# ScalarE in place of VectorE multiplies the first layer's centred rows by the normalisation's factor, and the orders up to the second product are changed

## What was changed

`FIRST_NORMS_BY_ACT` goes from 0 to 4, so the product of centred rows and factor for the four groups of the first layer is made by ScalarE's `normalize_act`, which has one instruction for each tile of 64 columns and the factor as its scale, and the four calls of `layer_norm_dve(dve, 0, g, 3)` are gone. The lists of all four engines are put into another order up to the second product. The work in them is otherwise the same. The cut part of the diff reorders the exponentials, the splits, the turned maxima and the first product.

```diff
--- before
+++ after
@@ -320,7 +320,7 @@
         SECOND_BY_DVE = [tuple(range(8)), (0, 1, 2, 3, 4, 5, 6, 7, 9, 11, 13, 15), (0, 1, 2, 3, 4, 5, 6, 7, 9, 11, 13, 15)]
         HIDDEN_BY_ACT = tuple(range(1, UNITS, 2))
         MAX_BY_DVE = (2, 3)
-        FIRST_NORMS_BY_ACT = 0
+        FIRST_NORMS_BY_ACT = 4
 
         def second_by_dve(al, u):
             return u in SECOND_BY_DVE[al]
@@ -485,10 +485,10 @@
             bounds_pool(pool)
             masks_pool(pool, 0, 8, 16)
             length_norm_pool(pool, 0)
+            split_rows(pool, 0)
             length_norm_pool(pool, 1)
-            split_rows(pool, 0)
+            split_rows(pool, 1)
             length_norm_pool(pool, 2)
-            split_rows(pool, 1)
             split_rows(pool, 2)
             length_norm_pool(pool, 3)
             split_rows(pool, 3)
@@ -798,34 +798,38 @@
             first_scales_act(act)
             spread_act(act, 0, 2)
             spread_act(act, 0, 3)
-            signs_act(act, 0, 1, 5)
+            signs_act(act, 0, 1, 16)
+            exp_act(act, 0, 0)
             hide_act(act, 1)
-            signs_act(act, 0, 5, 16)
             hide_act(act, 3)
-            exp_act(act, 0, 0)
             hide_act(act, 5)
             exp_act(act, 0, 1)
             hide_act(act, 7)
             hide_act(act, 9)
+            normalize_act(act, 0, 0)
             turned_act(act, turn_at("h", 0), 0)
             hide_act(act, 11)
             hide_act(act, 13)
+            turned_act(act, turn_at("h", 1), 1)
             hide_act(act, 15)
+            stack_act(act, 0)
+            normalize_act(act, 0, 1)
             exp_act(act, 0, 2)
-            turned_act(act, turn_at("h", 1), 1)
-            stack_act(act, 0)
+            max_act(act, 0)
+            max_act(act, 1)
+            stack_act(act, 1)
             turned_act(act, turn_at("h", 2), 2)
-            max_act(act, 0)
-            stack_act(act, 1)
-            max_act(act, 1)
+            normalize_act(act, 0, 2)
+            max_act(act, 2)
             exp_act(act, 0, 3)
-            for n in range(2, 7):
+            for n in range(3, 7):
                 max_act(act, n)
             stack_act(act, 2)
-            max_act(act, 7)
-            max_act(act, 8)
+            for n in range(7, 10):
+                max_act(act, n)
             turned_act(act, turn_at("h", 3), 3)
-            for n in range(9, 16):
+            normalize_act(act, 0, 3)
+            for n in range(10, 16):
                 max_act(act, n)
             stack_act(act, 3)
             for n in range(16, 28):
...
@@ -1363,169 +1379,167 @@
             second_dve(dve, 0, 0, 1)
             values_in_pieces(dve, 0, 0, 1)
             values_in_pieces(dve, 0, 1, 0)
-            last_piece(dve, 0, 0)
             values_in_pieces(dve, 0, 2, 0)
             values_in_pieces(dve, 0, 3, 0)
+            last_piece(dve, 0, 0)
             values_in_pieces(dve, 0, 1, 1)
-            masks_dve(dve, 0, 1, 2)
+            masks_dve(dve, 0, 1, 3)
+            second_dve(dve, 0, 1, 3)
+            values_in_pieces(dve, 0, 2, 1)
+            values_in_pieces(dve, 0, 3, 1)
             last_piece(dve, 0, 1)
-            second_dve(dve, 0, 1, 2)
-            masks_dve(dve, 0, 2, 3)
-            values_in_pieces(dve, 0, 2, 1)
-            second_dve(dve, 0, 2, 3)
             last_piece(dve, 0, 2)
-            values_in_pieces(dve, 0, 3, 1)
-            masks_dve(dve, 0, 3, 4)
             last_piece(dve, 0, 3)
+            masks_dve(dve, 0, 3, 5)
             second_dve(dve, 0, 3, 4)
+            masks_dve(dve, 0, 5, 6)
+            second_dve(dve, 0, 4, 6)
+            masks_dve(dve, 0, 6, 7)
             later_weights_dve(dve)
-            masks_dve(dve, 0, 4, 5)
-            hide_dve(dve, 0)
-            second_dve(dve, 0, 4, 5)
-            bounds_dve(dve)
-            masks_dve(dve, 0, 5, 6)
-            hide_dve(dve, 2)
-            second_dve(dve, 0, 5, 6)
-            masks_dve(dve, 0, 6, 7)
-            hide_dve(dve, 4)
             second_dve(dve, 0, 6, 7)
             masks_dve(dve, 0, 7, 8)
+            bounds_dve(dve)
+            second_dve(dve, 0, 7, 8)
+            hide_dve(dve, 0)
+            masks_dve(dve, 0, 8, 9)
+            hide_dve(dve, 2)
+            pair_dve(dve, 0, 0)
+            hide_dve(dve, 4)
+            masks_dve(dve, 0, 9, 10)
             hide_dve(dve, 6)
-            second_dve(dve, 0, 7, 8)
-            masks_dve(dve, 0, 8, 9)
-            pair_dve(dve, 0, 0)
-            masks_dve(dve, 0, 9, 10)
+            masks_dve(dve, 0, 10, 11)
+            hide_dve(dve, 8)
+            masks_dve(dve, 0, 11, 12)
+            hide_dve(dve, 10)
             pair_dve(dve, 0, 1)
-            hide_dve(dve, 8)
+            masks_dve(dve, 0, 12, 13)
+            pair_dve(dve, 0, 2)
             rows_dve(dve, 0, 0)
-            masks_dve(dve, 0, 10, 12)
-            pair_dve(dve, 0, 2)
+            masks_dve(dve, 0, 13, 14)
             residual_dve(dve, 0, 0, 0)
-            masks_dve(dve, 0, 12, 13)
-            hide_dve(dve, 10)
+            hide_dve(dve, 12)
+            residual_dve(dve, 0, 0, 1)
+            masks_dve(dve, 0, 14, 15)
             pair_dve(dve, 0, 3)
-            masks_dve(dve, 0, 13, 14)
+            masks_dve(dve, 0, 15, 16)
             rows_dve(dve, 0, 1)
-            masks_dve(dve, 0, 14, 15)
-            hide_dve(dve, 12)
+            statistics_dve(dve, 0, 0)
             residual_dve(dve, 0, 1, 0)
-            masks_dve(dve, 0, 15, 16)
+            layer_norm_dve(dve, 0, 0, 2)
+            residual_dve(dve, 0, 1, 1)
             hide_dve(dve, 14)
-            residual_dve(dve, 0, 0, 1)
-            statistics_dve(dve, 0, 0)
-            residual_dve(dve, 0, 1, 1)
-            layer_norm_dve(dve, 0, 0, 2)
+            unit_rows_dve(dve, 0)
             statistics_dve(dve, 0, 1)
+            layer_norm_dve(dve, 0, 1, 2)
+            scaled_keys_dve(dve, 0)
+            keys_dve(dve, 0)
+            unit_rows_dve(dve, 1)
             pair_dve(dve, 0, 4)
-            unit_rows_dve(dve, 0)
-            layer_norm_dve(dve, 0, 0, 3)
             pair_dve(dve, 0, 5)
-            scaled_keys_dve(dve, 0)
+            scaled_keys_dve(dve, 1)
             rows_dve(dve, 0, 2)
-            keys_dve(dve, 0)
+            pair_dve(dve, 0, 6)
             residual_dve(dve, 0, 2, 0)
-            layer_norm_dve(dve, 0, 1, 2)
+            keys_dve(dve, 1)
             residual_dve(dve, 0, 2, 1)
-            layer_norm_dve(dve, 0, 1, 3)
             statistics_dve(dve, 0, 2)
-            unit_rows_dve(dve, 1)
+            max_dve(dve, 1)
             layer_norm_dve(dve, 0, 2, 2)
-            scaled_keys_dve(dve, 1)
-            keys_dve(dve, 1)
-            pair_dve(dve, 0, 6)
             pair_dve(dve, 0, 7)
+            unit_rows_dve(dve, 2)
+            rows_dve(dve, 0, 3)
             scaled_keys_dve(dve, 2)
-            rows_dve(dve, 0, 3)
+            residual_dve(dve, 0, 3, 0)
             keys_dve(dve, 2)
-            residual_dve(dve, 0, 3, 0)
-            max_dve(dve, 1)
             residual_dve(dve, 0, 3, 1)
-            unit_rows_dve(dve, 2)
             max_dve(dve, 3)
             statistics_dve(dve, 0, 3)
             max_dve(dve, 4)
             layer_norm_dve(dve, 0, 3, 2)
             max_dve(dve, 5)
+            unit_rows_dve(dve, 3)
             max_dve(dve, 6)
-            unit_rows_dve(dve, 3)
             max_dve(dve, 7)
-            layer_norm_dve(dve, 0, 2, 3)
             max_dve(dve, 9)
             scaled_keys_dve(dve, 3)
             max_dve(dve, 10)
             keys_dve(dve, 3)
-            max_dve(dve, 11)
-            layer_norm_dve(dve, 0, 3, 3)
-            for n in range(12, 20):
+            for n in range(11, 20):
                 max_dve(dve, n)
             join_max_dve(dve, 0)
...
@@ -1921,134 +1935,144 @@
             row_pe(pe, 3)
             later_wa_pe(pe)
             stay_warm_pe(pe, 7)
-            unit_pe(pe, 0, (1, 0, 2), 0)
-            unit_pe(pe, 0, (0, 2, 1), 1)
-            unit_pe(pe, 0, (1, 0, 2), 2)
-            unit_pe(pe, 0, (1, 0), 3)
+            unit_pe(pe, 0, (1, 2, 0), 0)
+            unit_pe(pe, 0, (2, 0, 1), 1)
+            unit_pe(pe, 0, (1, 2, 0), 2)
+            unit_pe(pe, 0, (0, 2), 3)
+            for jp in range(4, 6):
+                unit_pe(pe, 0, (2,), jp)
+            unit_pe(pe, 0, (0,), 4)
             wnorm_pe(pe)
-            for jp in range(3, 5):
-                unit_pe(pe, 0, (2,), jp)
-            unit_pe(pe, 0, (0, 1), 4)
-            unit_pe(pe, 0, (0, 2), 5)
-            unit_pe(pe, 0, (0,), 6)
-            unit_pe(pe, 0, (1,), 5)
-            unit_pe(pe, 0, (0,), 7)
-            for jp in range(6, 8):
+            for jp in range(5, 8):
+                unit_pe(pe, 0, (0,), jp)
+            unit_pe(pe, 0, (2,), 6)
+            for jp in range(3, 7):
                 unit_pe(pe, 0, (1,), jp)
             for jp in range(0, 4):
                 unit_pe(pe, 0, (3,), jp)
```

(232 more changed lines are left out.)

21 lines of the change are left out of this document (3 added, 18 removed).

## The computation

```python
def _L0_gnn_ref(inputs, adj, W, a):          # layers 2 and 3 have the same form
    Wh = inputs @ W
    e = (Wh @ a_src)[:, None] + (Wh @ a_dst)[None, :]
    e = jnp.where(e > 0, e, ALPHA * e)
    scores = jnp.where(adj > 0, e, NEG_BIG)
    return jax.nn.elu(jax.nn.softmax(scores, axis=1) @ Wh)

def _L1_gnn_ref(h, adj, w_k, w_q):
    h = h - h.mean(axis=-1, keepdims=True)
    h = h / jnp.maximum(jnp.linalg.norm(h, axis=-1, keepdims=True), EPS)
    scores = (h @ w_k) @ (h @ w_q).T / jnp.sqrt(jnp.float32(EMB))
    a = adj.astype(jnp.float32) * softmax(scores)
    a = a / a.sum(axis=-1, keepdims=True)
    result = a
    a = a @ a; result = result + a / 2
    a = a @ a; result = result + a / 6
    return result @ h

def _layernorm(x, eps=1e-05):
    return (x - mean(x)) / jnp.sqrt(var(x) + eps)

x = _layernorm(x + _L0_gnn_ref(x, adj, L0_gnn_W, L0_gnn_a))
x = _layernorm(x + _L1_gnn_ref(x, adj, L1_gnn_w_k, L1_gnn_w_q))
x = _layernorm(x + _L2_gnn_ref(x, adj, L2_gnn_W, L2_gnn_a))
x = _layernorm(x + _L3_gnn_ref(x, adj, L3_gnn_W, L3_gnn_a))
```

## The kernel as it stood

| | before |
|---|---|
| median of 3 runs | 360.03 us (359.98 to 360.18) |
| the profiled execution's own time | 359.99 us |
| its span in the trace | 357.8 us |
| PE busy (share of the span) | 340.2 us (95%) |
| DVE (VectorE) busy | 277.7 us (78%) |
| ACT (ScalarE) busy | 229.2 us (64%) |
| POOL (GpSimd) busy | 84.5 us (24%) |
| chain that ended last, by engine | PE 40%, DVE 23%, ACT 14%, DMA 9%, issue 7%, POOL 5% |

### One profiled run, no edit

The page is one execution under the profiler, slowest core; times in us unless marked ns, Lnnn a source line. Parts: engine busy times, 40 slices in busy tenths (PEclk is TensorE's granted clock), DMA queues, the critical chain, the costliest instruction groups (busy, mean ns, idle before and its releaser), DMA issues.

```text
span 357.8 us, 9800 instructions
## 1 busy us (share of the span) xinstructions
PE 340.2 (95%) x4065; PEld 296.4 (83%) x4065; DVE 277.7 (78%) x677; ACT 229.2 (64%) x286; POOL 84.5 (24%) x106
## 2 busy tenths in 40 slices
PE   8899989989999999999999999999999999999991
PEld 5688989744446677689999999999999999899991
DVE  2997999898999999994533322358979979979995
ACT  3999996599999989760000000027999849899530
POOL 8415457462220000000000000122103433213332
PEclk9999999999999999999999999999999999999997
DMA  8999930000000000000000000000000000000000
GB/s 143 105 150 106 107 31 0 3 1 2 0 3 0 2 2 3 0 4 2 3 2 2 4 2 2 2 4 2 0 3 2 2 3 2 1 2 2 2 31 29
DMA packets 5835, 6.81 MB, mean 19 GB/s; under 512 B 416, under 2 KB 5280, under 8 KB 5792
## 3 DMA queue, kind: packets, MB, share of 16 engines
q0 software_dynamic: 4352, 4.20, 12.7%
q1 hardware_dynamic: 1296, 1.73, 1.5%
q10 hardware_dynamic: 144, 0.26, 0.2%
HBM read 18.24 MB, written 0.52 MB: 52 GB/s over the span
## 4 chain that ended last, share of the span: by engine, by line
PE 40%; DVE 23%; ACT 14%; DMA 9%; issue 7%; POOL 5%; POOLq 0%; ACTq 0%; DVEq 0%
PE psum L1893 23%; DMA adj<-adj_t 9%; ACT prob L576 8%; DVE prob L1028 5%; PE psum L1901 4%; PE psum L1902 4%; PE psum L1869 4%; PE psum L1669 3%; POOL adj L482 3%; DVE prob L1132 2%; DVE prob L1114 2%; DVE y L1171 2%; ACT prob L675 2%; DVE stats L874 1%; DVE prob L1149 1%
## 5 line engine op out<-in xcount | busy, mean ns | idle before, releaser
L1669 PE MATMUL psum<-prob 128*128 128x195 bf16 x1536 | 141.3, 249 | 4.2 <-DVE prob L1132 2.0
L1669 PEld LDWEIGHTS psum<-prob 128*128 128x128 fp8e4 x1536 | 134.4, 96 | 8.0 <-DVE prob L1132 3.2
L576 ACT ACTIVATE prob<-r_row,sd 128x1024 int8<-128x1024 f32 x96 | 101.6, 1141 | 0.2
L1893 PE MATMUL psum<-val,prob 128*128 128x128 f16 x1536 | 87.3, 218 | 0.0
L1893 PEld LDWEIGHTS psum<-val,prob 128*128 128x128 f16 x1536 | 86.6, 97 | 0.1
L528 ACT ACTIVATE xT<-psum 128x256 f32<-128x256 f32 x12 | 4.5, 377 | 81.0 <-PE psum L1567 76.0
L1901 PE MATMUL psum<-adj,hide 128*128 128x512 fp8e4 x128 | 48.6, 379 | 2.0 <-ACT r_row L662 1.4
L1902 PE MATMUL psum<-r_row 72*128 72x512 bf16 (+1 forms) x128 | 48.6, 380 | 0.0
L428 POOL TENSOR_SCALAR v<-mv 128x4 f32<-128x4 f32 (+1 forms) x13 | 5.5, 421 | 167.1 <-DVE mv L881 167.1
L932 DVE TENSOR_REDUCE e<-psum 128x256 f32<-128x512 f32 x12 | 8.3, 691 | 43.6 <-PE psum L1893 43.6
L1114 DVE TENSOR_TENSOR prob<-prob,adj 128x512 int32<-128x512 int32 x48 | 34.0, 713 | 7.9 <-ACT prob L576 4.7
(11 more groups left out here) (126 smaller groups left out, 367.2 us busy)
## 6 DMA issues: line engine op xcount, KB each, us to landing
adj<-adj_t POOLq DMA_DIRECT2D x16, 256.0 KB, 22.7
x<-x_rows SPq DMA_DIRECT2D x1, 512.0 KB, 8.1
out_rows<-x SPq DMA_DIRECT2D x3, 128.0 KB, 1.8
wts<-weights SPq DMA_DIRECT2D x1, 278.0 KB, 4.3
xT<-x_turned ACTq DMA_DIRECT2D x1, 256.0 KB, 3.3
xT<-x_turned SPq DMA_DIRECT2D x1, 256.0 KB, 3.5
wts<-weights SPq DMA_DIRECT2D x1, 131.0 KB, 3.1
out_rows<-x SPq DMA_DIRECT2D x2, 64.0 KB, 1.7
```

Source lines behind the costliest of these rows:

```text
L576: act.activation(signs[:, gs, jt, :], r_row[:, gs, :], ACT.Sign, bias=sd[:, al, jt, 1:2]).then_inc(signs_ready, 1)
L1669: last = pe.matmul(pair_sums(n)[:, t, m, :], mask[m][:, g, jt, i * PART:(i + 1) * PART], upper[al][:, jt, m].rearrange("p k f -> p (k f)") ...
L1893: last = pe.matmul(product_sums(k, q), prob16[:, g, jt, a, q * PART:(q + 1) * PART], val16[:, (n + 1) % 2, jt, 0:HALF], start=(q == 0 and ...
```

## Timing with the edit

The edit hardly moved the run time (+0.42%).

| | before | changed |
|---|---|---|
| median of 6 runs each | 359.89 us (359.58 to 360.18) | 361.36 us (361.13 to 361.92) |
| ratio to before, 95% interval | | 1.0042 (1.0031 to 1.0052) |
| span of the profiled execution | 357.8 us | 359.3 us |
| VectorE busy | 277.7 us | 275.9 us |
| ScalarE busy | 229.2 us | 232.6 us |

The kernel became 1.5 us slower, where 2 us faster had been forecast. The work went from one engine to the other as counted, but the time did not follow.

What follows compares the result with a forecast made beforehand. Bounds taken: TensorE until 66 us, ScalarE from 67 to 104 us, then VectorE. An earlier start of 3.6 less 2.0 us gives 1.6 us, with some tenths from the mask about 2 us: 358.0 us, range 355.4 to 360.6.

Steps and rivals of the forecast that it cites:

- the maxima start up to 3.6 us earlier, and so their stage ends 1.6 us earlier: First maxima move ahead of pair 7's last five units, up to 3.6 us earlier; less 2.0 us on ScalarE, 1.6 us gained.
- an earlier last mask: In the early lists, the last mask done earlier may give some tenths of a microsecond.
- VectorE's 1.67 us less: VectorE loses four multiplications of 0.418 us, 1.67 us in all, so it can follow the earlier end of the maxima.
- the limit from 104 us on: Behind the maxima, VectorE was taken as the bound, busy 27.12 of 28 us, with nothing lengthening that stage.
- ScalarE's price: ScalarE gets sixteen multiplications of 0.333 us, at most 5.3 us, estimated as 4 us with overlap, 1 us per group.
- The other two groups: Two of the four groups fall among the maxima, where ScalarE is the limit, and cost 2 us there.
- The other side: Keys no earlier, maxima start unchanged, ScalarE carries 2 us more, moved masks lose 0.5 us: 362 us; chance of slower 0.18.

## Afterwards

### Why the prediction was wrong

**The main cause.** The changed kernel is 1.5 us slower because the third of the 32 blocks of the maxima is copied out of PSUM 1.2 us later, at 72.70 us instead of 71.52 us. From there to the last copy ScalarE's list has almost no slack (between 72 and 105 us it is busy for 32.4 of 33 us before and 32.5 now), so the delay is carried on. About 0.3 us is added: the list now holds the last group's multiplication (0.95 us) and its exponential (0.3 us), and in exchange one copy of rows and a short wait, 0.8 us together, no longer stand ahead of the last block. The last copy comes 1.49 us later, at 105.66 instead of 104.17 us, and the products behind it start as much later and end the kernel later.

**The third block is held twice.** On TensorE, the changed list puts 17 units of the first layer behind the transposition of the first group's centred rows, where the kernel before has 15. That transposition cannot run before VectorE has the rows; it started at 53.8 us before and at 54.2 us now. Two units of 0.72 us more stand behind it, and the third block's bank is free only when the last of them are done and VectorE has taken their sums: at 71.5 us, for which TensorE waits 0.94 us, instead of 69.6 us. So TensorE starts the block at 71.63 instead of 69.91 us, and the copy follows 1.07 us behind. On ScalarE, the multiplication of group 2 holds the list until 72.6 us; it starts at 71.58 us, when GpSimd has made its factor. Each hold is enough alone to keep the third copy late. With the multiplications put back on VectorE and the new orders kept, the third copy stayed at 72.83 us and the kernel took 360.9 us. With 14 matmuls of the last units left out and the multiplications kept on ScalarE, it stayed at 72.81 us and 361.3 us. With both, it came at 71.74 us and the kernel took 360.5 us (360.1 us in the execution whose trace shows the copy). That run leaves work out; none keeps all the work and moves the units back, or puts the multiplication behind the third copy. In the kernel before, with TensorE's clock kept up by six matmuls of constants, the multiplications alone moved it to 72.70 us and the kernel took 361.0 us, 1.2 us more.

**The step that failed: the maxima start up to 3.6 us earlier, and so their stage ends 1.6 us earlier.** The forecast took the start of the first block for the start of the stage. The first two copies came 2.3 and 2.7 us earlier, where up to 3.6 us had been forecast, but only two blocks have a PSUM bank that the first layer leaves early. The third needs the bank of the last pair's sums, and with it the end of all first-layer work. Its products ended at 70.5 instead of 67.0 us, since two blocks and two more units now stand in front of them, and VectorE had taken the last sums at 71.5 instead of 69.6 us. What counts is when that bank is free, and not the start of the first two blocks. In both kernels two copies stand ahead of the third, so starting them earlier made the list behind them no shorter. The stage of the maxima ended 1.5 us later, where 1.6 us earlier had been forecast.

**The step that was left out: TensorE loses time in the first 45 us.** The forecast expected some tenths to be gained from an earlier last mask. That mask was done 0.2 us earlier, at 51.1 us. But VectorE's new order brings the last pieces of the values, a set of weights and the sums of the pairs later (TensorE waited 1.9, 0.9 and 2.0 us for them, against 0.2, 0 and 0.7 us before); TensorE was busy for 27.8 of the 33 us from 12 to 45 us, against 31.0 us before. In the old lists this alone costs: with only the first 48 us reordered the kernel took 361.8 us, 2.1 us more. In the changed kernel it is no longer what decides. With the old order restored there, and the clock kept up, the kernel took 361.2 us, since TensorE only came earlier to the transposition and waited for VectorE, which had itself waited 2.49 us for the adjacency's last transfer. So the two parts of the new order do not add; TensorE's start behind the transposition is the later of its own arrival and of the centred rows.

**VectorE's 1.67 us less was right in size, and no gain from it was seen.** Its busy time fell by 1.8 us over the kernel. With only the multiplications moved off it the kernel became 1.2 us slower; no run takes them off VectorE without giving them to ScalarE, so what they are worth alone is not shown. Among the maxima VectorE waits for ScalarE's copies, 2.6 us now against 2.0 us before between 72 and 105 us, so part of what it saves there turns into waiting. The forecast also took VectorE for the limit from 104 us on, from 27.12 busy of 28 us. TensorE was as full, 27.46 of 28 us, and its work did not shrink.

**ScalarE's price was about right.** Four groups at 1.05 us each, 4.2 us, were forecast as 4 us, and the first two did fall ahead of the maxima. As instructions overlap at their ends, ScalarE's busy time rose by 3.4 us in all. The Trainium skill, in VectorE: DVE Perf Modes, on the TRN2 errata, says that an instruction of ScalarE that reads SBUF pays a fixed cost, so that many small tiles pay it many times. The trace agrees: four instructions of 64 columns took 1.05 us, where one exponential of 256 columns took 0.42 us. The other two groups fell in the stage where ScalarE sets the pace. The forecast priced them at 2 us there, and they hold the list for about 0.95 us each. It set an early start against them, which the third block did not have.

**The other side was named, with another mechanism.** The forecast's way to a slower kernel was that the keys come no earlier and the maxima start where they did, at 362 us. The keys did come earlier and the maxima did start earlier; the loss was at the third block, at 361.4 us.

### What to carry to other kernels

When work of the next stage is pushed in ahead of the end of the last one, ask how many pieces have a free buffer, and date the stage by the first piece that needs one still in use. Where two engines' lists meet at one point, look at both for what they hold in front of it: taking away one of two holds gives nothing, and reads as if that part cost nothing. A new list is judged by the work that stands behind the first thing it must wait for, not by how early the engine gets there.

### What the runs showed of the hardware

After a wait of TensorE of two to three microseconds its clock can fall, and that cost 0.9 and 1.5 us here. In the changed kernel with the first 45 us of VectorE's and TensorE's lists put back into the old order, TensorE waited 2.81 us and the granted clock was 0.50 in the 2 us behind it and 0.74 in the next two. In the kernel before with the multiplication alone moved, two matmuls lay 1.97 us apart (76.54 to 78.51 us), and the clock was 0.82, 0.50 and 0.83 in the three windows of 2 us from 78 us on. In the kernel before, the same wait was 1.57 us from start to start (75.65 to 77.22 us) and the clock stayed at 1.00. While the clock was at 0.50, matmuls of 512 columns started every 0.43 us instead of 0.22. The Trainium skill, in TensorE: Matmul & The Clock Gate, in its part on the clock gate, says that an idle array is given the lower clock. The traces agree in that each fall follows a wait; the array was at work again while the clock was at 0.50. With twelve and with six matmuls of constants put into the waits the clock stayed at 1.00, and the profiled executions took 361.12 and 361.14 us instead of 362.02 and 362.61 us; of the second difference, 0.2 us stood before the fall (the third copy at 72.70 and 72.91 us). By their mean clocks, not all executions have the fall. With the multiplication alone moved, the mean clock of the whole span was 0.988 in the execution that took 362.61 us and 0.993 to 0.996 in the three that took 360.97 to 361.51 us. With the early lists restored it was 0.989 to 0.991 in three that took 361.52 to 362.17 us and 0.995 in one that took 360.97 us. An experiment that moves a wait should have its clock read first.
